# Row of maxima and output projection in 64-column halves behind the weighing, with new places for the small jobs of TensorE

## What was changed

The row of maxima and the output projection are computed by matmuls of 64 columns each, one half of the output partitions after the other, instead of 128. In `places`, the output projection moves from `early` of p = 1 and p = 5 to `late` of p = 2 and p = 6; the second key block for the maxima (`ka`) from `late` of p = 0 to `early` of p = 1; the eight value blocks (`v`), four in each of the first two pairs before, are now two in each of the first four pairs, both `early`; the two bias jobs of the first pair move too.

```diff
--- before.py
+++ after.py
@@ -110,29 +110,27 @@
         first, second = [("max", half + 1, i)], [("max", half + 1, i + 1)]
     if p == 0:
         early = [("ka", st + 1, 0)] if nxt else []
-        late = [("ka", st + 1, 1)] if nxt else []
     elif p == 1:
-        early = [("proj", 2 * st - 2)] if st else [("bias_row", 0)]
-        late = [("sum", 2 * st - 1)] if st else [("bias_wide", 0)]
+        early = [("ka", st + 1, 1)] if nxt else []
+        late = [("sum", 2 * st - 1)] if st else []
     elif p == 2:
         early = [("q", st + 1, 0)] if nxt else []
-        late = [("v", 4 * st)] if st < 2 else []
+        late = [("proj", 2 * st - 2)] if st else [("bias_row", 0)]
     elif p == 3:
         early = [("kd", st + 1, 0)] if nxt else []
         late = [("row", 2 * st + 1)]
     elif p == 4:
+        early = [("v", 2 * st)] if st < PAIRS // 2 else []
+    elif p == 5:
         early = [("q", st + 1, 1)] if nxt else []
-        late = [("v", 4 * st + 1)] if st < 2 else []
-    elif p == 5:
-        early = [("proj", 2 * st - 1)] if st else []
         late = [("sum", 2 * st)] if nxt else [("token_sum", 2 * st)]
     elif p == 6:
         early = [("kd", st + 1, 1)] if nxt else []
-        late = [("v", 4 * st + 2)] if st < 2 else []
         if not nxt:
             second = [("token_proj", 2 * st)]
+        late = [("proj", 2 * st - 1)] if st else [("bias_wide", 0)]
     elif p == 7:
-        early = [("v", 4 * st + 3)] if st < 2 else []
+        early = [("v", 2 * st + 1)] if st < PAIRS // 2 else []
         late = [("row", 2 * st + 2)] if nxt else []
     return first, second, early, late
 
@@ -361,9 +359,9 @@
                 pe.wait_ge(s["neg_max_ready"], half + 1)
                 out = take(("row", half))
                 for t in range(TILES):
-                    last = nc.tensor.matmul(out[:, t * P:(t + 1) * P],
-                                            neg_max[:, t, :, :].rearrange("p h x -> p (h x)"), m.ident_bf[:, :],
-                                            start=True, stop=True)
+                    for h in range(2):
+                        last = nc.tensor.matmul(out[HALF[h], t * P:(t + 1) * P], neg_max[:, t, h, :], m.ident_bf[:, :],
+                                                start=True, stop=True)
                 last.then_inc(s["misc_full"], 1)
 
             def score(u):
@@ -444,9 +442,10 @@
                 pe.wait_ge(s["w_out_loaded"], 48)
                 out = take(("proj", half))
                 for t in range(TILES):
-                    tok = slice(t * P, (t + 1) * P)
-                    last = nc.tensor.matmul(out[:, tok], heads_out[:, tok], w_out[:, half // 2, :],
-                                            start=True, stop=True)
+                    for j in range(2):
+                        tok = slice(t * P + j * HD, t * P + (j + 1) * HD)
+                        last = nc.tensor.matmul(out[HALF[j], t * P:(t + 1) * P], heads_out[:, tok], w_out[:, half // 2, :],
+                                                start=True, stop=True)
                 last.then_inc(s["misc_full"], 1)
 
             def project_raw(half):
```

## The computation

```
x = x + layernorm(attn0(layernorm(x)))      # the change acts here
x = x + layernorm(ffn0(layernorm(x)))
x = x + layernorm(attn1(layernorm(x)))
x = x + layernorm(ffn1(layernorm(x)))

def attn0(data, W_qkv, b_qkv, W_out, b_out):   # data (2, 1024, 128), 16 heads of 64
    qkv = data @ W_qkv + b_qkv
    q, k, v = ...                               # each (n, l, 16, 64)
    scores = einsum('nqhd,nkhd->nhqk', q, k)
    attention = softmax(scores / sqrt(64), axis=3)
    out = einsum('nhql,nlhd->nqhd', attention, v).reshape(n, l, 1024)
    return out @ W_out + b_out
```

## Where the time went without the edit

| what | value |
|---|---|
| time, median of 2 runs | 487.32 us (487.07 to 487.58) |
| profiled execution: its own time | 489.18 us |
| profiled execution: span of the slowest core (core 7) | 487.2 us |
| spans of the 8 cores | 482.2 to 487.2 us |
| PE busy | 461.9 us (95%), 2733 matmuls |
| PE weight loads busy | 243.9 us (50%) |
| VectorE busy | 287.7 us (59%) |
| ScalarE busy | 255.5 us (52%) |
| GpSimd busy | 317.1 us (65%) |
| chain that ended last | PE 86%, DVE 7%, ACT 3% |
| granted TensorE clock, core 7 | 0.984 (1.00 from 38 to 355 us) |

### Profiler output for the unedited kernel

The page is one execution under the profiler, slowest core; times in us unless marked ns, Lnnn a source line. Parts: engine busy times, 40 slices in busy tenths (PEclk is TensorE's granted clock), DMA queues, the critical chain, the costliest instruction groups (busy, mean ns, idle before and its releaser), DMA issues.

```text
span 487.2 us, 7367 instructions; the slowest of 8 cores (482.2 to 487.2 us)
## 1 busy us (share of the span) xinstructions
PE 461.9 (95%) x2733; PEld 243.9 (50%) x2733; DVE 287.7 (59%) x545; ACT 255.5 (52%) x384; POOL 317.1 (65%) x187
## 2 busy tenths in 40 slices
PE   3989999999999999999999999999998999978995
PEld 1555444454445445445445545445455463534895
DVE  6765554656565655756566565655478445693533
ACT  4764655555654645655555554645543655322554
POOL 4447696886979699797988979797973937000000
PEclk9999999999999999999999999999997979999999
DMA  4200001131020201104111100100002900000000
GB/s 113 38 13 0 2 1 34 28 34 34 0 45 2 33 13 19 35 2 82 3 32 30 7 23 2 34 2 23 22 2 51 283 13 1 1 0 1 2 1 11
DMA packets 30935, 13.07 MB, mean 27 GB/s; under 512 B 17450, under 2 KB 27828, under 8 KB 30900
## 3 DMA queue, kind: packets, MB, share of 16 engines
q1 hardware_dynamic: 30900, 12.60, 12.3%
HBM read 12.34 MB, written 0.19 MB: 26 GB/s over the span
## 4 chain that ended last, share of the span: by engine, by line
PE 86%; DVE 7%; ACT 3%; POOL 1%; issue 1%; DMA 1%; SPq 0%; POOLq 0%; DVEq 0%; ACTq 0%
PE pv L412 24%; PE scores L391 18%; PE mx L345 10%; PE misc L448 3%; PE misc L323 3%; PE misc L422 2%; PE misc L325 2%; PE misc L324 2%; PE A_half L1598 1%; PE scores L397 1%; PE B_half L1598 1%; DVE stats_half L1042 1%; PE B_half L1470 1%; PE misc L318 1%; PE misc L364 1%
## 5 line engine op out<-in xcount | busy, mean ns | idle before, releaser
L1032 POOL TENSOR_TENSOR key_sum<-key_sum,probs 128x1024 f32<-128x1024 f32 (+1 forms) x96 | 222.5, 2318 | 23.6 <-ACT probs L643 13.4
L792 DVE TENSOR_REDUCE maxima<-mx 128x2 f32<-128x1024 f32 x120 | 146.9, 1224 | 116.4 <-PE mx L345 116.4
L643 ACT ACTIVATE probs<-scores 128x1024 f32<-128x1024 f32 x128 | 124.4, 1024 | 65.0 <-PE scores L391 52.7
L412 PE MATMUL pv<-probs,v 128*64 128x512 f32 x512 | 123.8, 605 | 0.0
L345 PE MATMUL mx<-ka,q_hi 64*128 64x512 f32 x248 | 63.3, 506 | 0.0
L412 PEld LDWEIGHTS pv<-probs,v 128*64 128x64 f32 x512 | 31.1, 136 | 54.5 <-issue 46.9
L391 PE MATMUL scores<-q_hi,kd_hi 64*128 64x512 f32 x256 | 54.0, 417 | 0.0
L391 PE MATMUL scores<-q_lo,kd_hi 64*128 64x512 f32 x256 | 50.5, 390 | 0.0
L391 PE MATMUL scores<-q_hi,kd_lo 64*128 64x512 f32 x256 | 50.5, 389 | 0.0
L345 PEld LDWEIGHTS mx<-ka,q_hi 64*128 64x128 f32 x248 | 23.4, 185 | 43.1 <-issue 22.5
L1032 POOL TENSOR_TENSOR key_sum<-probs 128x1024 f32<-128x1024 f32 (+1 forms) x16 | 36.9, 2309 | 5.4 <-ACT probs L643 5.4
(11 more groups left out here) (341 smaller groups left out, 648.5 us busy)
## 6 DMA issues: line engine op xcount, KB each, us to landing
inv_sum<-inv_sums SPq DMA_DIRECT2D x28, 128.0 KB, 3.1
w_raw<-in_L_ffn_W_dram SPq DMA_DIRECT2D x8, 256.0 KB, 5.8
w<-in_L_ffn_W_dram SPq DMA_DIRECT2D x8, 256.0 KB, 7.0
w_raw<-in_L_attn_W_qkv_dram SPq DMA_DIRECT2D x8, 128.0 KB, 2.5
sum_cols<-row_sum SPq DMA_DIRECT2D x56, 1.0 KB, 1.7
x<-in_L_attn_data_dram SPq DMA_DIRECT2D x4, 128.0 KB, 3.6
probs<-in_L_attn_W_qkv_dram SPq DMA_DIRECT2D x2, 256.0 KB, 5.4
w_out<-in_L_attn_W_out_dram SPq DMA_DIRECT2D x1, 512.0 KB
```

The costliest lines, as they stand in the source:

```text
L412: last = nc.tensor.matmul(pv[HALF[h], :], v[:, kt, cols], probs[:, u % RING, h, :], start=kt == 0, stop=kt == KEY_TILES - 1)
L643: nc.scalar.activation(probs[:, u % RING, :, :], scores[u % 2][:, :, :], ACT.Exp, scale=HD ** -0.5).then_inc(s["exp_done"], 1)
L792: nc.vector.tensor_reduce(maxima[:, i // 2, :, i % 2], mx[:, :, :], X, ALU.max).then_inc(s["mx_free"], 1)
L1032: nc.gpsimd.tensor_tensor(key_sum[half % 2][:, heads, :], old, probs[:, u % RING, heads, :], ALU.add).then_inc(s["keys_added"], 1)
```

## A guess before measuring

The prediction took TensorE to bound the attention stage. Row 1.5 us plus projection 2.4 us less VectorE's 2 us made 1.9 us off, so 485.3 us, 8 times in 10 between 482.0 and 488.5.

## Timing with the edit

About level: a run takes 0.43% less time than it did.

| | before | with the change |
|---|---|---|
| time, median | 487.67 us (12 runs) | 485.64 us (13 runs) |
| ratio | | 0.9957 (95% interval 0.9946 to 0.9969) |
| profiled execution, its own time | 489.18 us | 484.8 us |
| span of the slowest core | 487.2 us (core 7) | 482.7 us (core 5) |
| cores, fastest to slowest | 482.2 to 487.2 us | 480.1 to 482.7 us |

The change is 0.43% faster, 2.1 us (487.67 x 0.0043; by the interval 1.5 to 2.6 us). The two spans are 4.5 us apart, but part of that is no work of the change: before, the slowest core had a granted clock of 0.984, after it 0.992.

A forecast was written before the change was run, and what follows sets the result against it.

The forecast's parts named there:

- What bounds the stage: Attention stage: TensorE's matmuls follow one another without a gap, and a small job costs what it adds to that stream.
- The change of the array's shape: Behind the weighing on TensorE: 1.87 us to the row of maxima, 1.71 of it streaming, so about 0.16 us.
- The projection: Output projection on TensorE: in halves its matmuls stream in 0.85 us, 0.1 to 0.24 us less, over 14 about 2.4 us.
- The row: Row of maxima on TensorE: in halves 0.08 to 0.12 us less each, over 15 rows about 1.5 us.
- The moved key and value blocks: Key block and value blocks in `places`: moving them changes where a change of shape is paid, not how often.
- The cost on VectorE: Addition to y, 0.68 us, ahead of the first maxima's reduction: about 0.15 us remains, over 14 about 2 us added.
- The strongest way to a slower kernel: VectorE's loop: the full 0.68 us falls in 14 times, 9.5 us, less 3.9 us gained, giving 493 us.

## Looking back

### Why the prediction was right, and which of its terms were mis-sized

The measured outcome, 0.43% or 2.1 us faster (interval 1.5 to 2.6), is what is left of a gain and a loss. Running the output projection and the row of maxima in 64-column halves takes about 3.6 us off the attention stage (median of the 8 cores 314.5 instead of 318.1 us, with every job at its old place); the new places give 1.9 us back (316.4 us), through VectorE. The forecast said 1.9 us off, by 1.5 + 2.4 - 2. Its mechanism held, and so did its sum, but that the sum fits so well is partly luck: the row was put 0.5 us too high, the projection 0.7 us too low and the loss 0.2 us too low.

**What bounds the stage.** It was said that TensorE's matmuls follow one another and a small job costs what it adds to them. That held: with every kernel that was run, the steps read off TensorE's timeline account for the difference in the stage's length from before within 0.3 us. The stage holds 13 of the 14 projections; with the change, 13 waits of 0.17 us less 13 x 0.22 and 1.0 for the rows come to -1.7 us, and -1.7 was measured; the gap is widest with both jobs in halves at their old places, -3.9 by the steps and -3.6 measured.

**The change of the array's shape.** It was put at about 0.16 us behind the weighing, 1.87 us less the 1.71 in which eight matmuls stream. The part that falls away there is 0.10 us: the step from the weighing's start to the job behind it went from 1.87 to 1.77 us. The rest of the 0.16 lies at the other end: with the projection in halves ahead of the weighing, the weighing's own step went from 1.87 to 1.81 us. The Trainium skill, page "TensorEngine Tiling (Array Packing)", section "Key Properties", says that changing the tiling mode, and not just the tile, drains TensorE. The trace agrees, at 0.10 us for this pair of shapes: in halves the projection's first weight load starts 0.24 us ahead of its matmul, while the weighing still runs, and whole it starts together with its matmul.

**The projection.** 0.1 to 0.24 us less each was expected, with streaming at 0.85 us and loads that don't bind; measured 0.22 (0.87 us added instead of 1.09), so 3.1 us for 14 and not 2.4. Streaming was sized well and is no faster in halves: from the second of 8 whole matmuls, or the second of 8 pairs, to the end it takes 0.94 us either way. What is saved is 0.10 us between the last matmuls of the weighing and the first of the projection (0.43 instead of 0.53) and 0.10 us between the first and the second (0.11 instead of 0.21), as in halves the first weight loads are over by then. The forecast's 2.4 us, 0.17 for each, left about half of this second part out.

**The row.** 0.08 to 0.12 us less was expected over 15 rows, 1.5 us. This term was sized too high: with the row alone in halves the stage became 1.0 us shorter, 0.06 to 0.07 us a row. In 7 of the 15, a job for new keys stands ahead of the weighing, and the row gains only 0.03 us: it starts 1.84 us after the weighing's start instead of 1.77. VectorE reads these keys out of the one PSUM bank that the small jobs share until 0.15 us before such a row starts; that the bank holds the row is read from these times, and no run took that wait away.

**The moved key and value blocks.** They were said to change nothing. With the new places alone the stage became 1.9 us longer: the waits before the second maxima are 13 x 0.16 = 2.1 us, and the moved key block gives 0.2 us back. In the first period two key blocks no longer follow each other through the shared bank, where the second waited for ScalarE to read the first; together they cost 1.83 us instead of 2.02. That is a small gain that the forecast didn't have.

**The cost on VectorE.** It was put at about 0.15 us a projection, 2 us in all, since the addition to `y` (0.69 us) now stands between the projection and the reduction of the first maxima, on which the second maxima wait. Measured 0.17 us: the second maxima start 0.50 us after the last scores instead of 0.33. It is paid 13 times, 2.2 us, as no maxima come after the last projection. With the addition cut to a quarter (the rest left out) this wait fell away and the stage became 1.8 us shorter; the same cut in the kernel before changed nothing. The strongest way to a slower kernel, that the whole 0.68 us would fall into the loop, did not come about: the addition starts 0.12 us after the first maxima have started, and their reduction could not start before 0.54 us, so only what reaches beyond that costs time.

**The sum again.** By these steps 14 projections, 15 rows, 13 waits and the first period give 3.1 + 1.0 - 2.2 + 0.2 = 2.1 us, the measured 2.1. The interval of 1.5 to 2.6 us and the 0.3 us that the steps leave in the stage are both wider than this agreement.

**What stays open.** With both jobs in halves and every job at its old place, the stage took 314.5 and 314.6 us in two runs against 316.4 with the change. That the whole kernel then is 1.9 us faster than the change is likely, since the rest is untouched, but it isn't shown. One execution of it with a mean granted clock of 0.986 or more on every core took 483.96 us, where four such executions of the kernel before, on the same chip, took 487.06 to 488.21; a single one is not enough.

### What to carry to other kernels

A small job that takes the array's shape of a neighbour saves a change of shape on one side, ahead of the neighbour or behind it (0.22 us a projection at either place here), so it need not be moved for that. Before a job is moved, look at who fetches its result and what that engine has to do next: an addition of 0.69 us off the critical path became 0.17 us on it, because it slid in front of a reduction in a loop without slack. Such a loop shows in the profile as a weight load that waits on the same engine again and again, and as a step before it that is longer than its neighbours by a constant.

### What the runs showed of the hardware

Two matmuls of 64 columns side by side stream as fast as one of 128: from the second on, 7 pairs and 7 whole matmuls of the projection both take 0.94 us. To the next job the 16 matmuls in halves took 0.97 us, the 8 whole ones 1.09, and the difference lies between the first and the second.

One stray wait came up with the change and in both runs with the halves at the old places, on one or two of the 8 cores each: the splitting of the weights on VectorE (128x256, two tensors from SBUF) took over 2 us and held a reduction of maxima behind it (with the change on cores 0 and 2, whose stage took 317.1 and 317.4 us where the median is 316.4). Timelines of the second run with both jobs in halves, core 6, GpSimd 232 to 246 us and VectorE 240 to 246 us:

```profile
231.41 12.46 POOL L1033 TENSOR_TENSOR key_sum<-key_sum,probs 128x1024 f32<-128x1024 f32 x5
...
241.81 2.34 DVE L738 TENSOR_TENSOR w_lo<-w_raw,w_hi 128x256 fp32r<-128x256 f32 x1
244.08 1.21 DVE L793 TENSOR_REDUCE maxima<-mx 128x2 f32<-128x1024 f32 x1
```

GpSimd's five additions end at 243.87 us, the split 0.28 us later at 244.15, and the reduction behind it comes late, so that one pair of second maxima waited 0.9 us. This is no chance: of the 398 such splits between 30 and 350 us in the eight traces, 383 started while a GpSimd instruction ran, took 0.53 to 2.53 us, and ended 0.28 to 0.29 us after that instruction did, every one; the 15 that started beside an idle GpSimd took 0.41 to 0.42 us. The Trainium skill, page "SBUF — State Buffer", section "SBUF: two separate sides", says that a VectorE instruction with two SBUF inputs and a GpSimd instruction that reads SBUF share a pair of ports as a lock: the one that starts first has it for the whole of the instruction, and the other waits. These traces agree, with the split as the one that waits; that ports are the cause no run separates from another lock between the two engines.
